# The tail of a graph layer with residual and layer norm: late groups shared out by halves

### What does this kernel compute?

```python
h = x @ W_loop.T
vals = (h + b_loop) * sigmoid(h @ Wg_loop.T + bg_loop)
out = relu((adj == 1).swapaxes(-1, -2) @ vals)     # per graph
y = x + out
return (y - mean(y)) / sqrt(var(y) + 1e-5)         # over the 128 features
```

### Which lines change?

`PAIRED` goes from 14 to 12, so groups 12 and 13 get a pow and a shift each. All normalising goes by halves of two graphs. GpSimd takes all of group 10; ScalarE does the first graph of 11 before its last gate. From group 12 on, each half is stored by itself. On VectorE `scale_var` of a group stands between `make_y` and `measure` of the next, and the shift of group 14, which nobody reads, is no longer made.

```diff
@@ -26,13 +26,16 @@
 AHEAD = 12
 MASKS = 4
 VALS = 3
-PAIRED = 14
+WHOLE_STORES = 12
+PAIRED = 12
 LO_ROW = 32
 STEEP = 1024.0
 
-NORM_POOL = {10: (0, 1, 2), 11: (), 12: (), 13: (), 14: (), 15: (2,)}
-NORM_ACT = {10: (3,), 11: (0, 1, 2, 3), 12: (0, 1, 2, 3), 13: (0, 1, 2, 3), 15: (3,)}
-NORM_DVE = {14: (0, 1, 2, 3), 15: (0, 1)}
+
+NORM_POOL = {(15, 1): (2,)}
+NORM_ACT = {(11, 0): (0, 1), (11, 1): (2, 3), (12, 0): (0, 1), (12, 1): (2, 3), (13, 0): (0, 1), (13, 1): (2, 3),
+            (15, 1): (3,)}
+NORM_DVE = {(14, 0): (0, 1), (14, 1): (2, 3), (15, 0): (0, 1)}
 
 
 def gnn_resnorm_kernel(nc, x, adj, w_fwd, w_bwd, w_loop, wg_fwd, wg_bwd, wg_loop,
@@ -186,14 +189,14 @@
             eng.wait_ge(one, value)
             eng.sem_inc(waits_apart, 1)
 
-        def norm_pool(g):
-            return NORM_POOL.get(g, (0, 1, 2, 3))
-
-        def norm_act(g):
-            return NORM_ACT.get(g, ())
-
-        def norm_dve(g):
-            return NORM_DVE.get(g, ())
+        def norm_pool(g, i):
+            return NORM_POOL.get((g, i), () if g > 10 else (2 * i, 2 * i + 1))
+
+        def norm_act(g, i):
+            return NORM_ACT.get((g, i), ())
+
+        def norm_dve(g, i):
+            return NORM_DVE.get((g, i), ())
 
         def unit(g):
 
@@ -203,12 +206,12 @@
         def of_unit(tile, g):
             return tile[:, g // 2 * 2:g // 2 * 2 + 2, :] if g < PAIRED else tile[:, g:g + 1, :]
 
-        def through(of, g):
-
-            return sum(len(of(j)) > 0 for j in range(g + 1))
+        def through(of, g, i):
+
+            return sum(len(of(j, h)) > 0 for j in range(g + 1) for h in range(2) if (j, h) <= (g, i))
 
         def wait_all_stored(eng):
-            eng.wait_ge(stored, 16 * (GROUPS + 1))
+            eng.wait_ge(stored, 16 * (GROUPS + GROUPS - WHOLE_STORES))
 
         block = ctx.enter_context(nc.Block())
 
@@ -228,9 +231,17 @@
             def load_adj(g):
                 sp.dma_start(adj_sb[:, g, :, :], adj_g[g]).then_inc(adj_in[g], 16)
 
-            def store(g, graphs):
-                cut = slice(graphs[0], graphs[-1] + 1)
-                sp.dma_start(out_g[g, :, cut, :], rows[:, g, cut, :]).then_inc(stored, 16)
+            def wait_normalised(eng, g, i):
+                if norm_pool(g, i):
+                    eng.wait_ge(o_pool, through(norm_pool, g, i))
+                if norm_act(g, i):
+                    eng.wait_ge(o_act, through(norm_act, g, i))
+                if norm_dve(g, i):
+                    eng.wait_ge(o_dve, through(norm_dve, g, i))
+
+            def store_half(g, i):
+                wait_normalised(sp, g, i)
+                sp.dma_start(out_g[g, :, 2 * i:2 * i + 2, :], rows[:, g, 2 * i:2 * i + 2, :]).then_inc(stored, 16)
 
 
             sp.wait_ge(w_in, 16)
@@ -238,20 +249,21 @@
             for g in range(2, AHEAD + 1):
                 load_x(g)
                 load_adj(g - 2)
-            for g in range(LAST):
-                if norm_pool(g):
-                    sp.wait_ge(o_pool, through(norm_pool, g))
-                if norm_act(g):
-                    sp.wait_ge(o_act, through(norm_act, g))
-                if norm_dve(g):
-                    sp.wait_ge(o_dve, through(norm_dve, g))
-                store(g, range(GB))
+            for g in range(WHOLE_STORES):
+                wait_normalised(sp, g, 0)
+                wait_normalised(sp, g, 1)
+                sp.dma_start(out_g[g], rows[:, g, :, :]).then_inc(stored, 16)
                 if g + AHEAD <= GROUPS:
                     load_adj(g + AHEAD - 1)
                 if g + AHEAD < LAST:
                     load_x(g + AHEAD + 1)
-            sp.wait_ge(o_dve, through(norm_dve, LAST))
-            store(LAST, range(GB // 2))
+            store_half(12, 0)
+            store_half(12, 1)
+            store_half(13, 0)
+            store_half(13, 1)
+            store_half(14, 0)
+            store_half(14, 1)
+            store_half(15, 0)
 
             sp.wait_ge(general_ready, 1)
             with sp.If(sp.value_load(general[0:1, 0:1]) != 0):
@@ -289,29 +301,39 @@
                 pool.wait_ge(var_ready, unit(g))
                 pool.tensor_tensor(of_unit(rstd, g), of_unit(var_eps, g),
                                    minus_half[:, 0:2 if g < PAIRED else 1, :], ALU.pow).then_inc(rstd_ready, 1)
+
+            def make_shift(g):
                 pool.wait_ge(neg_ready, unit(g))
                 pool.wait_ge(rstd_ready, unit(g))
                 pool.tensor_tensor(of_unit(shift, g), of_unit(neg_mean, g), of_unit(rstd, g), ALU.mult)\
                     .then_inc(shift_ready, 1)
 
-            def normalise(g, graphs):
-                pool.wait_ge(shift_ready, unit(g))
-                for b in graphs:
+            def normalise(g, i):
+
+                pool.wait_ge(shift_ready, unit(g) - (g > 14))
+                for b in norm_pool(g, i):
                     ts = pool.tensor_scalar(rows[:, g, b, :], rows[:, g, b, :], rstd[:, g, b:b + 1],
                                             shift[:, g, b:b + 1], ALU.mult, ALU.add)
-                if b == norm_pool(g)[-1]:
-                    ts.then_inc(o_pool, 1)
+                ts.then_inc(o_pool, 1)
 
             for g in range(0, 10, 2):
                 make_rstd(g)
-                normalise(g, norm_pool(g))
-                normalise(g + 1, norm_pool(g + 1))
+                make_shift(g)
+                for j in (g, g + 1):
+                    normalise(j, 0)
+                    normalise(j, 1)
             make_rstd(10)
-            normalise(10, norm_pool(10))
+            make_shift(10)
+            normalise(10, 0)
+            normalise(10, 1)
             make_rstd(12)
+            make_shift(12)
+            make_rstd(13)
+            make_shift(13)
             make_rstd(14)
             make_rstd(15)
-            normalise(15, norm_pool(15))
+            make_shift(15)
+            normalise(15, 1)
 
             pool.wait_ge(general_ready, 1)
             with pool.If(pool.value_load(general[0:1, 0:1]) != 0):
@@ -494,12 +516,13 @@
                                bias=1.0 - STEEP, scale=STEEP,
                                accum_out=row_steep[:, g:g + 1]).then_inc(mask_ready, 1)
 
-            def normalise(g, graphs):
-                act.wait_ge(shift_ready, unit(g))
-                for b in graphs:
+            def normalise(g, i, only=None):
+
+                act.wait_ge(shift_ready, unit(g) - (g > 14))
+                for b in norm_act(g, i) if only is None else norm_act(g, i)[only:only + 1]:
                     a = act.activation(rows[:, g, b, :], rows[:, g, b, :], ACT.Identity,
                                        bias=shift[:, g, b:b + 1], scale=rstd[:, g, b:b + 1])
-                if b == norm_act(g)[-1]:
+                if b == norm_act(g, i)[-1]:
                     a.then_inc(o_act, 1)
 
             copy_hi(0)
@@ -517,12 +540,18 @@
                 if g + 2 < GROUPS:
                     fill_bias(g + 2)
             make_mask(LAST)
+
+            normalise(11, 0, 0)
             make_gate(LAST)
-            for g in (10, 11, 12, 13, 15):
-                normalise(g, norm_act(g))
-
-            act.wait_ge(o_pool, through(norm_pool, LAST))
-            act.wait_ge(o_act, through(norm_act, LAST))
+            normalise(11, 0, 1)
+            normalise(11, 1)
+            for g in (12, 13):
+                normalise(g, 0)
+                normalise(g, 1)
+            normalise(15, 1)
+
+            act.wait_ge(o_pool, through(norm_pool, LAST, 1))
+            act.wait_ge(o_act, through(norm_act, LAST, 1))
             act.dma_start(out_g[LAST, :, GB // 2:, :], rows[:, LAST, GB // 2:, :]).then_inc(stored, 16)
 
             act.wait_ge(general_ready, 1)
@@ -587,9 +616,9 @@
                 dve.tensor_scalar(of_unit(neg_mean, g), of_unit(stats[:, :, :, 1], g), -1.0, 0.0,
                                   ALU.mult, ALU.add).then_inc(neg_ready, 1)
 
-            def normalise(g):
+            def normalise(g, i):
                 dve.wait_ge(rstd_ready, unit(g))
-                for b in norm_dve(g):
+                for b in norm_dve(g, i):
                     ts = dve.tensor_scalar(rows[:, g, b, :], rows[:, g, b, :], stats[:, g, b, 1:2],
                                            rstd[:, g, b:b + 1], ALU.subtract, ALU.mult)
                 ts.then_inc(o_dve, 1)
@@ -605,19 +634,22 @@
                 copy_lo(g + 2)
                 if g >= 1:
                     measure(g - 1)
+
             make_vals(14)
             make_y(13)
+            scale_var(12)
             measure(13)
-            scale_var(12)
             make_vals(15)
             make_y(14)
+            scale_var(13)
             measure(14)
+            make_y(15)
             scale_var(14)
-            make_y(15)
             measure(15)
             scale_var(15)
-            normalise(14)
-            normalise(15)
+            normalise(14, 0)
+            normalise(14, 1)
+            normalise(15, 0)
 
```

### Where does the old version spend its time?

One profiled execution on the slowest core, in us unless ns is written; L12 is line 12 of the kernel. 1 busy time (PEld: TensorE's weight loads), 2 busy tenths in 40 slices (PEclk: granted clock), 3 DMA queues, 4 the chain that ended last, 5 costly groups with the idle time before them and its releaser, 6 DMA issues.

```text
span 58.7 us, 1300 instructions
## 1 busy us (share of the span) xinstructions
PE 49.4 (84%) x397; PEld 46.9 (80%) x397; DVE 46.4 (79%) x112; ACT 48.8 (83%) x98; POOL 35.8 (61%) x72
## 2 busy tenths in 40 slices
PE   3999999999999999999999999999999994500200
PEld 3475999999999999999999999999999993400000
DVE  0046448399999989998999899999989999999500
ACT  0836889999999989999998999999989969898300
POOL 6300000000029999899989998999999887669300
PEclk9999999999999999999999999999999999975555
DMA  0559999999999999999999995865106600665593
GB/s 0 145 179 296 252 320 299 290 291 290 291 290 293 293 278 285 267 290 316 258 299 338 303 310 156 264 189 152 37 0 179 179 11 0 179 179 165 163 284 108
DMA packets 25663, 12.80 MB, mean 218 GB/s; under 512 B 820, under 2 KB 25656, under 8 KB 25656
## 3 DMA queue, kind: packets, MB, share of 16 engines
q1 hardware_dynamic: 24712, 12.26, 77.6%
q10 hardware_dynamic: 944, 0.46, 2.7%
HBM read 8.52 MB, written 4.19 MB: 216 GB/s over the span
## 4 chain that ended last, share of the span: by engine, by line
PE 72%; DVE 17%; POOL 2%; issue 1%; ACT 1%; DVEq 0%; ACTq 0%; POOLq 0%
PE hg_ps L361 23%; PE sum_ps L376 18%; PE xT_ps L355 11%; PE hg_ps L366 11%; DVE stats L579 5%; PE hg_ps L334 4%; DVE rows L573 4%; DVE vals L568 3%; POOL rstd L290 2%; DVE var_eps L585 1%; ACT gate L486 1%; DVE rows L593 1%; DVE xT_lo L561 1%; PE hg_ps L345 1%; PE sum_ps L385 1%
## 5 line engine op out<-in xcount | busy, mean ns | idle before, releaser
L290 POOL TENSOR_TENSOR rstd<-var_eps,minus_half 128x8 f32<-128x8 f32 (+1 forms) x9 | 13.6, 1510 | 16.4 <-DVE var_eps L585 16.4
L300 POOL TENSOR_SCALAR rows<-rows,rstd,shift 128x128 f32<-128x128 f32 x44 | 19.1, 450 | 0.7
L376 PE MATMUL sum_ps<-vals,mask 128*128 128x128 f32 x128 | 17.0, 275 | 0.7 <-DVE vals L568 0.7
L361 PE MATMUL hg_ps<-wcat_hi,xT_hi 128*128 128x256 f32 x64 | 17.2, 302 | 0.0
L376 PEld LDWEIGHTS sum_ps<-vals,mask 128*128 128x128 f32 x128 | 15.6, 192 | 0.9 <-issue 0.9
L361 PE MATMUL hg_ps<-wcat_lo,xT_hi 128*128 128x256 f32 x64 | 15.8, 281 | 0.0
L478 ACT ACTIVATE hg_ps<-bias_f 128x1024 f32<-128x1024 f32 x15 | 15.6, 1039 | 0.0
L568 DVE TENSOR_TENSOR vals<-hg_ps,gate 128x512 f32<-128x512 f32 x16 | 11.0, 690 | 2.4 <-ACT gate L486 2.1
L561 DVE TENSOR_TENSOR xT_lo<-xT_ps,xT_hi 128x512 fp32r<-128x512 f32 x16 | 10.9, 681 | 2.1 <-ACT xT_hi L472 2.1
L361 PEld LDWEIGHTS hg_ps<-wcat_hi,xT_hi 128*128 128x128 f32 x64 | 12.1, 189 | 0.4 <-issue 0.3
L579 DVE BATCH_NORM_STATS2 stats<-rows 128x6 f32<-128x256 f32 x32 | 12.1, 419 | 0.1
(11 more groups left out here) (41 smaller groups left out, 24.6 us busy)
## 6 DMA issues: line engine op xcount, KB each, us to landing
adj_sb<-in_adj SPq DMA_DIRECT2D x16, 256.0 KB, 5.6
rows<-in_x SPq DMA_DIRECT2D x15, 256.0 KB, 5.5
out<-rows SPq DMA_DIRECT2D x15, 256.0 KB, 2.7
rows<-in_x ACTq DMA_DIRECT2D x1, 256.0 KB, 3.3
out<-rows ACTq DMA_DIRECT2D x1, 128.0 KB, 3.0
out<-rows SPq DMA_DIRECT2D x1, 128.0 KB, 3.3
w_nat<-in_L_gnn_W_loop SPq DMA_DIRECT2D x1, 64.0 KB, 2.0
wg_nat<-in_L_gnn_Wg_loop ACTq DMA_DIRECT2D x1, 64.0 KB, 2.2
```

Source lines behind the costliest of these rows:

```text
L290: pool.tensor_tensor(of_unit(rstd, g), of_unit(var_eps, g), minus_half[:, 0:2 if g < PAIRED else 1, :], ALU.pow).then_inc(rstd_ready, 1)
L300: ts = pool.tensor_scalar(rows[:, g, b, :], rows[:, g, b, :], rstd[:, g, b:b + 1], shift[:, g, b:b + 1], ALU.mult, ALU.add)
L361: pe.matmul(hg_ps[g % 2][:, b, :, :], xT_hi[:, g % 2, b * N:(b + 1) * N], w[:, :, :], start=False, stop=True, skip_group_check=True)
L376: mm = pe.matmul(sum_ps[g % 2][:, b, :], mask[:, g % MASKS, b, :], vals[:, g % VALS, b, :], start=True, stop=True)
```

### How fast was the old version?

| | before |
|---|---|
| time, median of 3 | 60.94 us |
| profiled execution, its own time | 60.53 us |
| its span | 58.7 us |
| busy: PE, DVE, ACT, POOL | 84%, 79%, 83%, 61% |
| stores of 256 KB from SyncE's queue, issue to landing, median | 2.7 us |
| last stores of 128 KB: SyncE's queue, ScalarE's queue | 3.3 us, 3.0 us |

### What did the forecast say?

Stores, paced by finished rows, bound the end: last issue near 55.1 us, plus 0.9, about 0.55 and 0.9, gives a span of 57.5 instead of 58.7. Counting 1.1 of the 1.2 us gain, it forecast 59.8 us, range 59.4 to 60.3.

### Faster or slower?

The kernel now needs 1.5% less time.

The kernel after takes 60.14 us (median of 6, 59.7 to 60.18), the kernel before 61.09 us over six runs. The ratio is 0.9847, with a 95% interval of 0.9812 to 0.9882: faster by 0.95 us.

The account below looks back on a forecast made before the run.

Parts of the forecast that it names:

- what limits the tail: Last 10 us: the stores set the end, idle from 52.5 to 53.5 us, then full until about 57.8 us.
- the start of 12 and 13: ScalarE in the tail: 12 starts near 50.0 us instead of 50.9; 13 is done near 53.3 instead of 54.1.
- the shorter pow: GpSimd before group 12: its own pow takes about 1.0 us, where the paired one took 1.64.
- the sharing out of 10 and 11: ScalarE before the last gate: loses one graph of 10 (0.41 us) and does one of 11 in idle time.
- the last pow: End of the pows: starts about 0.1 us later than 52.83, through one more pair of small steps on VectorE.
- what is still in flight when group 15 is ready: Store tail: only the second half of group 14 should still be in flight before group 15 is ready.
- the last issue: End of the store tail: the last store is issued near 55.1 us instead of 54.99.
- The last term: Behind the last store's issue: 0.9 us until its data move, then about 0.55 us for 128 KB.
- the 1.2 us of the sum: Whole span: 57.5 us instead of 58.7, a gain of about 1.2 us, of which 1.1 was counted.

### Why was the prediction right in time and where it was not?

**Main cause.** The kernel became 0.95 us faster (61.09 to 60.14 us) chiefly because ScalarE begins on groups 12 and 13 0.72 us earlier: 2.08 us instead of 2.80 behind the start of its gate of group 15, called the last gate, from which the tails are measured (at 48.10 us in the trace of before, 48.58 in that of after). SyncE issues the stores in one order, so those of 14 and 15 wait until 13 is issued. With one pow for 12 and 13 put back (and with it VectorE's small steps of the pair behind the statistics of 13), the last store of 13 was issued 5.99 us behind the last gate, as before the change (6.01, against 5.29 after), and the kernel took 60.66 us, a ratio of 0.9958 (0.9919 to 0.9997) to the kernel before where the change gives 0.9847 (0.9812 to 0.9882): 0.4% is left of the 1.5%. The small steps are not what was lost there: with those of 12 to 14 alone put back behind the statistics, the kernel took 59.85 us. The rest comes from the shorter tail behind 13: the transfers end 3.72 us behind the issue of its last store with whole stores before the change (3.71 with whole stores put back alone) and 3.37 us with halves. The two terms, 0.72 and 0.35, make the 1.07 us by which the transfers end earlier behind the last gate (9.73 to 8.66).

**Right: what limits the tail.** The prediction said that the stores set the end, that they came bunched after a stretch without traffic, and that 13 was what they waited for. The transfers of the kernel after run in that stretch: their share from 4.4 to 5.4 us behind the last gate went from about 0.03 to about 0.48.

**Right: the start of 12 and 13.** It forecast 12 near 50.0 us and 13 done near 53.3 us on the clock of the old profile. Carried to that clock (0.48 us earlier, by the last gate), the trace has 50.18 and 53.37 us. Both parts of the mechanism are there: the shorter pow (1.01 us against 1.64), and the sharing out of 10 and 11: with one graph of 10 given back to ScalarE and its first graph of 11 put back behind the last gate, and nothing else, 12 began 0.33 us later.

**Wrong in sign: the last pow.** It was said to start 0.1 us later, because VectorE has one more pair of small steps ahead of it. Behind the last gate it starts 0.21 us earlier (4.52 against 4.73). Small steps behind a group's own statistics cost 0.27 us from those statistics to the next rows (0.95 us from the start of the one to the start of the other, against 0.68); standing between rows and statistics those of 13 cost 0.03 (0.74 against 0.71). The lines of before, for the rows and statistics of 14, its small steps and the rows of 15:

```profile
49.41 0.68 DVE L573 SCALAR_TENSOR_TENSOR rows<-sum_ps,rows 128x512 f32<-128x512 f32 x1
50.12 0.76 DVE L579 BATCH_NORM_STATS2 stats<-rows 128x6 f32<-128x256 f32 x2
50.92 0.17 DVE L585 TENSOR_SCALAR var_eps<-stats 128x4 f32<-128x4 f32 x1
51.00 0.16 DVE L587 TENSOR_SCALAR neg_mean<-stats 128x4 f32<-128x4 f32 x1
51.07 0.68 DVE L573 SCALAR_TENSOR_TENSOR rows<-sum_ps,rows 128x512 f32<-128x512 f32 x1
```

In the kernel after, the rows of 14 start at 49.88, its statistics at 50.62 and the rows of 15 at 51.30 us. The prediction counted instructions and not where they stood. No harm to the time shows: with the small steps of 14 alone put behind the statistics of 14 again, the last pow came 0.24 us later, and the kernel took 59.80 us, not longer.

**Wrong: what is still in flight when group 15 is ready.** The prediction had only the second half of 14 ahead of it, and one store from ScalarE's queue as the last. In the kernel after, the first half of 15 is normalised at 54.80 us and issued at 55.33, because SyncE is still issuing the halves of 13 and 14 at intervals of 0.41, 0.52 and 0.53 us. The transfers end 1.91 us behind that issue; the prediction had about 1.45 behind the last issue (0.9 to the first data, 0.55 for the data). The last term was put too low because both halves of 15 go out together: they are issued 0.12 us apart, at 55.21 and 55.33, and their 256 KB are an estimated 0.9 us at the windows' 280 to 290 GB/s. With two of the four graphs of 14 not stored, SyncE's last issue stayed (6.71 us behind the gate against 6.75), and the span behind the gate fell by only 0.08 us, though 128 KB are about 0.45 us of transfers: in the trace the order and pace of SyncE's issues, with the two halves of 15 at the end of them, hold the end there. The times do not settle it: that kernel took 59.71 us, a ratio of 0.9772 (0.9714 to 0.9831), whose interval overlaps that of the change. Nor is it shown what a faster pace would bring, because ScalarE's half of 15 is issued hardly earlier than SyncE's last.

**The size.** Predicted were 59.8 us and a gain of 1.1 us; measured are 60.14 and 0.95. The trace gives 1.08 us behind the last gate, near the 1.2 us of the sum. That is closer than its steps deserve, and in part luck: carried to the old profile, 0.48 us earlier, the last issue came at 54.85 us, on SyncE's queue, 0.25 us earlier than the 55.1 that was forecast for ScalarE's, and the transfers behind it took 0.46 us longer than said (1.91 against 1.45). The two errors partly cancel.

**What the parts are worth in time.** Only the loss of the single pow stands clear of the intervals. With whole stores for 12 to 14 put back alone the kernel took 60.32 us, with the old sharing of 10 and 11 alone 60.26 us; their ratios, 0.9888 and 0.9884, have intervals that overlap that of the change, and their losses, 0.29 and 0.33 us, are read from the span behind the last gate. VectorE's new order of small steps brought no time that these runs can show.

### What carries over to other kernels?

When the end of a kernel is a queue of stores, look for the piece that holds back the queue's order, here group 13, and pull its inputs forward; making the last piece ready earlier brought no time here while it waited behind the others. Smaller stores fill gaps, but each is an instruction on the issuing engine: when their transfers are about as short as that engine's interval between issues, fewer bytes need not move the end (0.08 us for 128 KB in the trace here). Compare tails from a common event behind the noise of the start, not from the start of the span.

### What did the runs show of the hardware?

A SyncE store of 128 KB holds its queue for 0.37 us when issued alone or first in a row, and 0.47 to 0.49 us further on in the row; from issue to issue it is then 0.41 to 0.53 us in the kernel after. With half the bytes in two of them the intervals were 0.41, 0.51 and 0.50 us, and in the kernel before, with 256 KB in each of the first two, 0.41 and 0.55 us (54.11, 54.52, 55.07), so they hardly follow the bytes. The Trainium skill, on its page "DMA: Bandwidth & Descriptors", section "Issuing engines are not separate DMA queues", says that starting transfers from several engines saves only the time to start them, usually small beside the transfer. In this tail it is not small: an interval of about 0.5 us stands against some 0.45 us for the data of a half (128 KB at the windows' 285 GB/s or so). A second issuing engine for 14 was not tried.

On VectorE a step that waits for the statistics right ahead of it starts 0.04 us after they end (50.92 against 50.12 + 0.76). One that waits for nothing so fresh starts before the record of the instruction ahead of it is over: `var_eps` at 50.48 us, while the rows of 14 run until 50.56 (49.88 + 0.68), and `neg_mean` 0.07 us later. The Trainium skill, on its page "VectorE: DVE Perf Modes", section "The DRAIN you can't avoid", has the next operation wait until the pipeline is empty, and adds that one that is not held starts earlier. The trace agrees with the addition: `var_eps` starts 0.08 us before the rows ahead of it end.

The statistics, too, wait for the rows right ahead of them, and where nothing stands between they start 0.03 us after these end (50.12 against 49.41 + 0.68). Small steps that stand there fit into that wait, and those of 13 cost 0.03 us instead of 0.27. This did not always come out so: the steps of 12 between the rows and the statistics of 13 cost about 0.16 us in the kernel after (0.88 us from start to start against 0.72 before), with a `var_eps` of 0.30 us, but only 0.01 us with whole stores (0.73), with one of 0.16. Why is open.
